# A fused attention-like block and mixture of experts on one core: new order of the opening work, of chunk preparation and of the fetch of results

## The chip, the cores and the metric

The kernel runs on one core of a Trainium2 chip. The metric is the device time of one execution in microseconds (us); the median of several runs is compared.

## The reference, cut to what matters

`x` has 1024 tokens of 256 numbers. A first block sends each token by its id to one of four experts, whose three weight matrices are one and the same 256x256 matrix of `ctx`. A second block has a shared feed-forward part and eight experts, of which each token takes the best two.

```
x = x + ctx_block(layernorm(x), ids, ctx)      # expert = ids // 3125; silu(h@W.T)*(h@W.T) @ W.T
h = layernorm(x)
base = (silu(h@Gb) * (h@Ub)) @ Db              # 256 -> 512 -> 256, every token
w, idx = top_k(softmax(h @ gate_w), 2); w = w / w.sum()
out = sum over e of comb[:, e] * ((silu(h@G[e]) * (h@U[e])) @ D[e])
x = x + out + base
```

## The kernel before, in words

All products are done in float32 accuracy with three matmuls: each operand is split in a high part (rounded to the matmul's type) and a low part (the rest), and lo*hi, hi*lo and hi*hi are added. So each weight chunk of 128x1024 has to be made in two passes: a high part (`high_chunk` on ScalarE or `high_part` on GpSimd) and a low part (`chunk_low` on VectorE or `low_part` on GpSimd). There are 27 chunks, three for each of the shared part (0 to 2) and the eight experts (3 to 26). Raw chunks come into a ring of four slots (`RAW`), so the load of chunk h waits until the low part of chunk h-4 is made. The finished chunks lie in a ring that holds the shared part and five experts; experts six to eight reuse slots and wait until the old expert's tiles are done (`POOL` waits on `f_dn`).

The program is written engine by engine, and each engine works its list in the order of the code. It has these stages.

- Opening: the tokens are sorted by ctx expert, which gives 8 tiles of 128 rows and 3 extra items (-1, -2, -3) for tiles that hold rows of two experts. GpSimd fetches the 11 items with indirect DMAs (`fetch`), in the order of `PAIRS`. SyncE (SP) loads raw chunks and writes zeros to the tail of `rows_done`.
- Ctx pairs: six pairs q run through `norm1`, `x_turn` (transpose), `x_high`/`x_low`, `up`, `silu`/`gated`, `a_turn`, `a_high`/`a_low`, `down`, `add_y`. `add_extra` adds the three extra items to their tiles, whose numbers it loads from a table, and `statistics2` of every pair waits for all three.
- Norms, routing and shared tiles: per pair `statistics2`, `root2` (GpSimd; a power), `norm2`, `norm_turn`, `norm_high`/`norm_low`, `logits`; per group `sum_logits`, `choose`, `ranks`, `slot_rows`, `scatter`. Between these stand the first six tiles of the shared part (`f_up_cols`, `gate`, `f_gated`, `f_turn`, `fa_high`/`fa_low`, `f_down`, `add_shared`). GpSimd's list is: `low_part(2)`, `root2(1)`, chunks 3, 4 and 5 each followed by one `root2`, `root2(5)`, and then 16 scatters of rows to `rows_in`, which is sorted by expert. ScalarE makes the other high parts.
- Tables: from the counts VectorE works out the tile tables (`t_ready`) and where each token's two results will lie (`back`, semaphore `t_back`).
- Routed tiles: 23 tiles (`RT_TILES`) go through `routed`: `f_up_cols(t)`, `fx_turn(t+1)`, `f_down(t-1)`, `f_turn(t)`. 19 of them are used for these inputs; the last expert has three (16 to 18 counted from 0), the one before it two (14 and 15). SP loads the rows of a tile (`load_x`) and stores its result (`store_y`); there is one buffer for each. After the scatters GpSimd waits for `t_back`, makes the low parts of chunks 6 to 17 (their high parts are ScalarE's, with `high_chunk` put between tiles), then issues four loads and makes the chunks 18 to 26 whole. A tile's `f_up_cols` waits until `w_los` shows that the third chunk of its expert has its low part.
- End: the last two shared tiles run after the routed ones. When all used tiles are stored, GpSimd fetches 16 blocks of results (two for each tile of tokens), VectorE adds them (`mix`), and GpSimd writes the 8 tiles to the output with indirect DMAs.

## Time and profile before

| what | us |
|---|---|
| median of 3 runs | 257.11 |
| lowest and highest | 255.33, 258.04 |
| the profiled execution | 256.49 |
| its span, from the first to the last instruction | 254.7 |
| mean granted TensorE clock in it | 0.904 |

Durations below are of the one profiled execution. "Granted clock" is the share of TensorE's full clock (2.4 GHz) that was granted in a stretch; 0.50 is the lower of its two levels (1.2 GHz). In a timeline row stand the start, the busy time, the engine, the line, the operation, its output and inputs, and how many instructions were merged; in brackets how long the engine had been idle before, and what ended that. SPq is SyncE's queue, which issues DMAs.

### The profile page before, as it was taken

The page shows a single profiled execution, that of the slowest core. Times are in us where ns is not written, and L with a number is a line of the kernel's source. Part 1 is how long each engine was busy: PE and PEld are TensorE (multiplying, and loading weights), DVE is VectorE, ACT ScalarE, POOL GpSimd, SP SyncE. Part 2 cuts the span into 40 slices and gives each one's busy share as a digit, 9 for nine tenths or more (in the row PEclk, how much of TensorE's full clock was granted, in tenths as well). Part 3 has the DMA queues.
Part 4 walks back from the last instruction along what each step waited for, and adds up shares of the span by engine and source line. Part 5 has one row for each costly group of instructions (what it writes and reads, how often), then busy time and mean ns, then how long its engine had stood idle before and what let it go on. Part 6 is the DMA issues. An engine that isn't in the chain of part 4 may idle for free.

```text
span 254.7 us, 4639 instructions
## 1 busy us (share of the span) xinstructions
PE 210.2 (82%) x1246; PEld 177.6 (70%) x1247; DVE 109.8 (43%) x304; ACT 98.5 (39%) x190; POOL 153.5 (60%) x132
## 2 busy tenths in 40 slices
PE   6872894889999939993999999996977999999510
PEld 1541893779898828882888878885866988988510
DVE  5845454756867382422025223423130332437820
ACT  2870464245354522253465325343141343344000
POOL 4676030988177739437179799999991000777770
PEclk9997599799999986999599999999797999999855
DMA  6997402022212730754431864344010121444320
GB/s 183 373 266 239 160 1 82 3 90 76 85 63 103 235 117 21 246 211 135 132 124 41 285 215 159 124 144 143 1 62 21 41 62 62 107 127 144 107 95 21
DMA packets 19515, 31.22 MB, mean 123 GB/s; under 512 B 2640, under 2 KB 14672, under 8 KB 19504
## 3 DMA queue, kind: packets, MB, share of 16 engines
q1 hardware_dynamic: 14624, 18.62, 22.5%
q0 software_dynamic: 3744, 11.41, 13.7%
q10 hardware_dynamic: 1136, 1.06, 1.4%
q8 instruction: 6, 0.10, 0.1%
q14 instruction: 5, 0.04, 0.0%
HBM read 22.82 MB, written 8.26 MB: 122 GB/s over the span
## 4 chain that ended last, share of the span: by engine, by line
PE 54%; POOL 18%; DVE 9%; DMA 8%; issue 5%; ACT 3%; DVEq 1%; SPq 1%; POOLq 0%; ACTq 0%
PE ps_up L1111 29%; PE ps_dn L1111 16%; POOL w_lo L438 6%; POOL w_hi L427 6%; PE ps_at L1102 5%; DMA io<-rows_in 4%; DMA xres<-in_x_dram,row_no 3%; PE ps_xT L1102 3%; DVE xres L1063 2%; POOL rows_in L452 2%; POOL out_dram L506 1%; POOL io L406 1%; PE ps_rt L1215 1%; DMA rows_in<-xa,slots 1%; DVE bn L868 1%
## 5 line engine op out<-in xcount | busy, mean ns | idle before, releaser
L438 POOL TENSOR_TENSOR w_lo<-raw,w_hi 128x1024 fp32r<-128x1024 f32 x25 | 59.4, 2386 | 32.2 <-ACT w_hi L520 27.1
L705 DVE TENSOR_TENSOR aT_lo<-ps_at,aT_hi 128x512 fp32r<-128x512 f32 (+1 forms) x37 | 25.2, 682 | 54.6 <-ACT aT_hi L520 54.6
L1111 PE MATMUL ps_up<-w_lo,xT_hi 128*128 (+2 forms) x126 | 43.0, 425 | 6.3 <-POOL w_lo L438 4.9
L1111 PE MATMUL ps_up<-w_hi,xT_lo 128*128 (+2 forms) x126 | 40.0, 401 | 5.1 <-DVE xT_lo L705 5.1
L1111 PE MATMUL ps_up<-w_hi,xT_hi 128*128 (+2 forms) x126 | 39.2, 395 | 0.0
L930 DVE TENSOR_TENSOR hid<-hid,ps_up 128x512 f32<-128x512 f32 x31 | 21.3, 686 | 41.0 <-PE ps_up L1111 40.9
L500 POOL DMA_INDIRECT raw<-rows_done,back x16 | 15.5, 972 | 29.5 <-DMA rows_done<-io 24.9
L1111 PEld LDWEIGHTS ps_up<-w_hi,xT_lo 128*128 128x128 f32 x126 | 25.1, 208 | 10.4 <-DVE xT_lo L705 5.3
L1111 PEld LDWEIGHTS ps_up<-w_lo,xT_hi 128*128 128x128 f32 x126 | 23.4, 209 | 10.8 <-issue 8.1
L1111 PE MATMUL ps_dn<-w_hi,aT_lo 128*128 (+1 forms) x146 | 25.8, 294 | 5.9 <-DVE aT_lo L705 5.9
L427 POOL TENSOR_TENSOR w_hi<-raw,zeros 128x1024 fp32r<-128x1024 f32 x12 | 28.7, 2394 | 1.8 <-DMA raw<-_ffn_expert_gate_up_dram 1.5
L604 ACT ACTIVATE hid<-ps_up 128x512 f32<-128x512 f32 x31 | 18.5, 598 | 27.4 <-PE ps_up L1111 27.3
L1111 PEld LDWEIGHTS ps_up<-w_hi,xT_hi 128*128 128x128 f32 x126 | 25.1, 207 | 4.9
L1111 PE MATMUL ps_dn<-w_lo,aT_hi 128*128 (+1 forms) x146 | 27.8, 307 | 0.8 <-ACT aT_hi L520 0.7
L520 ACT ACTIVATE aT_hi<-ps_at 128x512 fp32r<-128x512 f32 (+1 forms) x37 | 21.9, 591 | 13.4 <-PE ps_at L1102 10.7
L1111 PEld LDWEIGHTS ps_dn<-w_hi,aT_lo 128*128 128x128 f32 x146 | 21.4, 200 | 6.6 <-DVE aT_lo L705 6.6
L520 ACT ACTIVATE xT_hi<-ps_xT 128x256 fp32r<-128x256 f32 (+1 forms) x31 | 13.0, 418 | 33.2 <-PE ps_xT L1102 33.2
L1111 PE MATMUL ps_dn<-w_hi,aT_hi 128*128 (+1 forms) x146 | 25.5, 293 | 0.0
L1102 PE MATMUL ps_at<-ident,hid 128*128 128x128 f32 x146 | 23.9, 289 | 1.2 <-DVE hid L837 0.6
L1111 PEld LDWEIGHTS ps_dn<-w_lo,aT_hi 128*128 128x128 f32 x146 | 21.2, 195 | 2.4 <-ACT aT_hi L520 1.4
L1111 PEld LDWEIGHTS ps_dn<-w_hi,aT_hi 128*128 128x128 f32 x146 | 21.6, 201 | 0.0
L614 ACT ACTIVATE io<-ps_dn 128x256 f32<-128x256 f32 x23 | 8.8, 385 | 31.5 <-PE ps_dn L1111 24.8
(205 smaller groups left out, 281.4 us busy)
## 6 DMA issues: line engine op xcount, KB each, us to landing
raw<-_ffn_expert_gate_up_dram SPq DMA_DIRECT2D x10, 512.0 KB, 3.4
raw<-_ffn_expert_gate_up_dram POOLq DMA_DIRECT2D x6, 512.0 KB, 3.9
io<-rows_in SPq DMA_DIRECT2D x23, 128.0 KB, 2.1
rows_done<-io SPq DMA_DIRECT2D x23, 128.0 KB, 1.7
raw<-n_L_ffn_expert_down_dram SPq DMA_DIRECT2D x5, 512.0 KB, 3.5
raw<-n_L_ffn_expert_down_dram POOLq DMA_DIRECT2D x3, 512.0 KB, 4.2
raw<-in_ctx_dram SPq DMA_DIRECT2D x1, 1024.0 KB, 8.2
raw<-_L_ffn_base_gate_up_dram SPq DMA_DIRECT2D x2, 512.0 KB, 9.4
```

The lines of the kernel that those rows point to most:

```text
L427: g.tensor_tensor(w_hi[:, w:w + CH].rearrange("p (f d) -> p f d", d=D), raw[:, (h % RAW) * CH:(h % RAW + 1) * CH].rearrange("p (f d) -> p ...
L438: g.tensor_tensor(w_lo[:, w:w + CH], raw[:, (h % RAW) * CH:(h % RAW + 1) * CH], w_hi[:, w:w + CH], ALU.subtract).then_inc(w_los, 1)
L452: g.indirect_dma_start(out=xs[:, :], in_=xa[:, i, :], in_offset=None, out_offset=bass.IndirectOffsetOnAxis(ap=slots[:, i, k:k + 1].bitcast ...
L500: g.indirect_dma_start(out=got[:, TOPK * i + k, :], out_offset=None, in_=ys[0:RT_TILES * P, :], in_offset=bass.IndirectOffsetOnAxis(ap=bac ...
L520: a.activation(out, src, ACT.Copy).then_inc(done, 1)
L604: a.activation(hid[:, 0:I], ps_up[:, 0:I], ACT.Silu).then_inc(f_silu, 1)
L614: a.activation(y_out, ps_dn[:, 0:D], ACT.Copy).then_inc(f_y, 1)
L705: v.tensor_tensor(out, src, hi, ALU.subtract).then_inc(done, 1)
L930: v.tensor_tensor(hid[:, 0:I], hid[:, 0:I], ps_up[:, I:GU], ALU.mult).then_inc(f_act, 1)
L1063: v.scalar_tensor_tensor(out=xres[:, i, :], in0=got[:, TOPK * i + k, :], scalar=share[:, k, i:i + 1], in1=xres[:, i, :], op0=ALU.mult, op1 ...
L1102: last = nc.tensor.transpose(dst[:, k * P:(k + 1) * P], src[:, k * P:(k + 1) * P], ident[:, :])
L1111: last = m(dst, lhs(k)[a], rhs(k)[b], start=(n == 0 and k == 0), stop=(n == len(parts) - 1 and k == ks - 1))
```

## The change

GpSimd makes six chunks (2 to 7) whole in the opening, with a `root2` after each from the second on; ScalarE is relieved of the high parts of 2, 6 and 7. So twelve chunks instead of ten are loaded ahead of the routed tiles, and SP's remaining early loads are put one by one between `load_x` calls. The zeros of `rows_done` are written after chunk 7's load instead of before chunk 4's. VectorE loads the three table entries of `add_extra` early and puts other work between the three additions; `x_low(0)` goes ahead of `norm1(1)` and of `chunk_low(0)`. The ctx pairs run further ahead of the norms. `f_down(5)` goes ahead of the first routed tile, with six dummy matmuls (`warm(6)`) behind it, and `fa_low(5)` and `add_shared(5, 5)` go ahead of `fx_low(LEAD)`. GpSimd issues the late loads between low parts. Seven small VectorE instructions after routed tile 17 sort each token's two result positions, so that the lower one is surely of an expert before the last; GpSimd fetches the eight lower ones when the last expert but one is stored, and the other eight at the end. The additions of the results are grouped anew at the end (`MIX`).

```diff
-        POOL_CH = range(3, 6)
-        PAD_CH = 10
+        POOL_CH = range(2, 8)
+        PAD_CH = 12
...
             for h in range(DVE_CH, RAW):
                 load_chunk(h)
-            sp.dma_start(ys[RT_LEAST * P:RT_TILES * P, :].rearrange("(t p) d -> p t d", p=P),
-                         zeros[:, :].unsqueeze(1).to_broadcast([P, RT_TILES - RT_LEAST, D])).then_inc(st_zero, 16)
             for h in range(RAW, PAD_CH):
                 load_chunk(h)
+                if h == RAW + 3:
+                    sp.dma_start(ys[RT_LEAST * P:RT_TILES * P, :].rearrange("(t p) d -> p t d", p=P),
+                                 zeros[:, :].unsqueeze(1).to_broadcast([P, RT_TILES - RT_LEAST, D])).then_inc(st_zero, 16)
...
             load_x(0)
+            load_chunk(PAD_CH)
             for n in range(1, 3):
                 sp.wait_ge(f_xT, n)
                 load_x(n)
-            for h in range(PAD_CH, PAD_CH + RAW):
-                load_chunk(h)
+                load_chunk(PAD_CH + n)
+            load_chunk(PAD_CH + 3)
...
-            for n, some in enumerate(((14, 15), (16,), (17,))):
+            for n in range(EARLY_CH - PAD_CH - RAW):
                 step(n)
-                for h in some:
-                    load_chunk(h)
+                load_chunk(PAD_CH + RAW + n)
...
-            low_part(2)
-            root2(1)
-            for q, h in zip((2, 3, 4), POOL_CH):
+            for n, h in enumerate(POOL_CH):
                 pool.wait_ge(ld_raw[h], 16)
                 high_part(h)
                 low_part(h)
-                root2(q)
-            root2(5)
+                if n >= 1:
+                    root2(n)
             for group in range(len(GROUPS)):
                 scatter(group)
...
-            for h in range(EARLY_CH, EARLY_CH + RAW):
-                load_late(h)
+            for h in range(POOL_CH.stop, EARLY_CH):
+                low_part(h)
+                if h + RAW >= EARLY_CH:
+                    load_late(h + RAW)
...
-            used = pool.value_load(tab_stop[0:1, E - 1:E], min_val=RT_LEAST, max_val=RT_TILES)
             pool.wait_ge(st_zero, 16)
-            pool.wait_ge(f_yst, used * 16)
-            pool.sem_inc(pool_past, 1)
-            for i in range(NT):
-                for k in range(TOPK):
+            pool.wait_ge(t_split, 3)
+            for k in range(TOPK):
+                e = E - TOPK + k
+                used = pool.value_load(tab_stop[0:1, e:e + 1], min_val=e + 1, max_val=RT_TILES)
+                pool.wait_ge(f_yst, used * 16)
+                pool.sem_inc(pool_past, 1)
+                for i in range(NT):
                     g.indirect_dma_start(out=got[:, TOPK * i + k, :], out_offset=None, in_=ys[0:RT_TILES * P, :],
-                                         in_offset=bass.IndirectOffsetOnAxis(ap=back[:, i, k:k + 1].bitcast(U32), axis=0),
+                                         in_offset=bass.IndirectOffsetOnAxis(ap=slots[:, i, k:k + 1].bitcast(U32), axis=0),
...
-            high_chunk(2)
...
-            high_chunk(6)
...
-            high_chunk(7)
...
+            high_chunk(10)
...
+            high_chunk(11)
...
-            CH_BY_TILE = [1, 2, 2, 2, 1]
+            CH_BY_TILE = [2, 2, 1, 1]
...
-            def add_extra():
+            def add_extra(*some):
...
-                for b in range(NX):
-                    at = dve.value_load(tab_t[0:1, b:b + 1], min_val=0, max_val=NT - 1)
-                    rows = xres[:, ds(at, 1), :].rearrange("p a d -> p (a d)")
+                for b in some:
+                    if b > 0:
+                        dve.wait_ge(a_extra, b)
+                    rows = xres[:, ds(extra_at[b], 1), :].rearrange("p a d -> p (a d)")
                     v.tensor_tensor(rows, xe[:, b, :], rows, ALU.add).then_inc(a_extra, 1)
-                    dve.wait_ge(a_extra, b + 1)
...
+            extra_at = [dve.value_load(tab_t[0:1, b:b + 1], min_val=0, max_val=NT - 1) for b in range(NX)]
+            x_low(0)
             norm1(1)
             chunk_low(0)
-            x_low(0)
-            chunk_low(1)
             gated(0)
             x_low(1)
+            chunk_low(1)
...
             add_y(1)
-            add_extra()
+            a_low(2)
+            add_extra(0)
+            gated(3)
+            add_extra(1)
+            x_low(4)
+            add_extra(2)
             statistics2(1)
-            a_low(2)
-            gated(3)
-            x_low(4)
             add_y(2)
...
             v.tensor_tensor(back[:, :, :], slots[:, :, :], move_f[:, :, :], ALU.add).then_inc(t_back, 1)
+            fa_low(5)
+            add_shared(5, 5)
             fx_low(LEAD)
-            fa_low(5)
             f_gated(6)
-            add_shared(5, 5)
...
+            SPLIT = T_R0 + 18
+            with dve.Fori(T_R0 + 1, SPLIT) as t:
                 tile(t)
+            dve.wait_ge(st_rows, 16 * TOPK * NT)
+            chain(v.tensor_tensor(turned, back[:, :, 0], back[:, :, 1], ALU.is_gt))
+            chain(v.tensor_tensor(apart, share[:, 1, :], share[:, 0, :], ALU.subtract))
+            v.tensor_tensor(slots[:, :, 0], back[:, :, 0], back[:, :, 1], ALU.min).then_inc(t_split, 1)
+            v.tensor_tensor(slots[:, :, 1], back[:, :, 0], back[:, :, 1], ALU.max).then_inc(t_split, 1)
+            chain(v.tensor_tensor(apart, apart, turned, ALU.mult))
+            v.tensor_tensor(share[:, 0, :], share[:, 0, :], apart, ALU.add)
+            v.tensor_tensor(share[:, 1, :], share[:, 1, :], apart, ALU.subtract).then_inc(t_split, 1)
+            with dve.Fori(SPLIT, T_R1) as t:
+                tile(t)
-            MIX = [[0, 1, 2], [3, 4], [5], [6, 7]]
+            MIX = [[0, 1, 2], [3, 4, 5], [6, 7], []]
...
             f_down(4, 0, f_add, 4)
+            f_turn(5)
+            f_down(5, 0, f_add, 5)
+            warm(6)
             fx_turn(LEAD)
-            f_turn(5)
```

TensorE's list of the opening is put in the matching order: `down(2)`, `a_turn(3)`, `up(4)`, `x_turn(5)`, `down(3)`, `norm_turn(1)`, `a_turn(4)`, `f_up_cols(0)`, `down(4)`, `logits(1)`, `norm_turn(2)`, `f_turn(0)`, `up(5)`, and so on.

## Rows read from the trace of the kernel before

**Rows 1.** The page's part 1: busy time, share of the span, instructions of each engine.
```profile
PE 210.2 (82%) x1246; PEld 177.6 (70%) x1247; DVE 109.8 (43%) x304; ACT 98.5 (39%) x190; POOL 153.5 (60%) x132
```

**Rows 2.** The chain of waits in order of time: start, us, what.
```profile
13.63 7.81 DMA xres<-in_x_dram,row_no
...
90.14 2.42 DMA rows_in<-xa,slots
```

**Rows 3.** The tile `xres` in the first 45 us: its DMAs' time to landing.
```profile
DMA to landing us min/median/max: 3.4/5.6/7.8
```

**Rows 4.** Timeline of the ctx pairs, TensorE and VectorE.
```profile
21.55 0.41 DVE L827 TENSOR_SCALAR io<-io,scale,shift 128x256 f32<-128x256 f32 x1 [4.54 <-DMA xres<-in_x_dram,row_no]
...
24.28 0.80 PE L1111 MATMUL ps_up<-w_hi,xT_lo 128*128 128x256 f32 x2 [5.08 <-DVE xT_lo L705]
...
38.70 0.42 DVE L851 TENSOR_TENSOR xres<-ps_dn,xres 128x256 f32<-128x256 f32 x1 [0.47 <-ACT io L583]
...
45.15 0.51 PE L1111 MATMUL ps_dn<-w_hi,aT_lo 128*128 x2 [3.89 <-DVE aT_lo L705]
```

**Rows 5.** Timeline of GpSimd (POOL).
```profile
35.54 2.40 POOL L438 TENSOR_TENSOR w_lo<-raw,w_hi 128x1024 fp32r<-128x1024 f32 x1 [11.08 <-ACT w_hi L520]
44.57 0.57 POOL L444 TENSOR_TENSOR rstd<-veps,neg_half 128x1 f32<-128x1 f32 x1 [6.63 <-DVE veps L875]
...
45.37 2.37 POOL L427 TENSOR_TENSOR w_hi<-raw,zeros 128x1024 fp32r<-128x1024 f32 x1
...
51.09 2.41 POOL L427 TENSOR_TENSOR w_hi<-raw,zeros 128x1024 fp32r<-128x1024 f32 x1
...
71.03 1.06 POOL L452 DMA_INDIRECT rows_in<-xa,slots  x1 [0.16 <-issue]
...
95.12 9.38 POOL L438 TENSOR_TENSOR w_lo<-raw,w_hi 128x1024 fp32r<-128x1024 f32 x4 [4.01 <-DVE share L1047]
109.69 2.39 POOL L438 TENSOR_TENSOR w_lo<-raw,w_hi 128x1024 fp32r<-128x1024 f32 x1 [5.19 <-ACT w_hi L520]
...
143.60 2.38 POOL L427 TENSOR_TENSOR w_hi<-raw,zeros 128x1024 fp32r<-128x1024 f32 x1 [1.50 <-DMA raw<-_ffn_expert_gate_up_dram]
...
189.93 2.35 POOL L438 TENSOR_TENSOR w_lo<-raw,w_hi 128x1024 fp32r<-128x1024 f32 x1
217.18 1.03 POOL L500 DMA_INDIRECT raw<-rows_done,back  x1 [24.90 <-DMA rows_done<-io]
...
246.94 0.96 POOL L506 DMA_INDIRECT out_dram<-xres,row_no  x1 [0.30 <-issue]
```

**Rows 6.** Timeline of TensorE, routed tiles: first matmuls of `f_up_cols`, and one `fx_turn`.
```profile
96.98 1.21 PE L1111 MATMUL ps_up<-w_lo,xT_hi 128*128 x2
...
103.34 0.71 PE L1111 MATMUL ps_up<-w_lo,xT_hi 128*128 x2
...
121.41 0.69 PE L1102 MATMUL ps_xT<-ident,io 128*128 128x128 f32 x2 [4.64 <-DMA io<-rows_in]
...
208.62 0.71 PE L1111 MATMUL ps_up<-w_lo,xT_hi 128*128 x2
...
232.85 0.71 PE L1111 MATMUL ps_up<-w_lo,xT_hi 128*128 128x512 f32 x2
```

**Rows 7.** Waits: who waited for whom, us in total, times, longest.
```profile
PE ps_up L1111 <- POOL w_lo L438: 4.9, 2, 2.8
```

**Rows 8.** Stages: stretch, its length, busy time by engine, PEclk, DMA share, GB/s.
```profile
96.00:100.00 4.00, 4.00 (x13) 3.13 (x12) 1.12 (x2) 1.04 (x3) 4.00 (x3) 0.50 0.12 33
121.00:127.00 6.00, 5.59 (x22) 5.19 (x23) 0.42 (x1) 2.69 (x5) 0.89 (x1) 0.50 0.47 136
```

**Rows 9.** Timeline of VectorE at the end: additions of results, last `fa_low`, last `add_shared`.
```profile
237.66 2.83 DVE L1063 SCALAR_TENSOR_TENSOR xres<-raw,share,xres 128x256 f32<-128x256 f32 x6
...
240.41 0.68 DVE L705 TENSOR_TENSOR aT_lo<-ps_at,aT_hi 128x512 fp32r<-128x512 f32 x1
...
243.33 0.42 DVE L934 TENSOR_TENSOR xres<-ps_dn,xres 128x256 f32<-128x256 f32 x1 [0.41 <-PE ps_dn L1111]
```

More of the change, by code:

```diff
@@ L258, in xattn_moe_ffn @@
         t_step, t_ready = sem("t_step"), sem("t_ready")
-        t_back, t_ends, t_to, st_zero = sem("t_back"), sem("t_ends"), sem("t_to"), sem("st_zero")
+        t_back, t_split, t_ends, t_to, st_zero = sem("t_back"), sem("t_split"), sem("t_ends"), sem("t_to"), sem("st_zero")
         st_dummy, st_pad, st_rows = sem("st_dummy"), sem("st_pad"), sem("st_rows")
@@ L350, in step @@
                 store_y(n)
[L352 removed]
+            for n in range(EARLY_CH - PAD_CH - RAW):
                 step(n)
[L354 to L356 removed]
+                load_chunk(PAD_CH + RAW + n)
+            with sp.Fori(EARLY_CH - PAD_CH - RAW, RT_TILES - 3) as n:
                 step(n)
@@ L468, in _ @@
             pool.wait_ge(t_back, 1)
-            for h in range(POOL_CH.stop, EARLY_CH):
-                low_part(h)
             def load_late(h):
@@ L634, in _ @@
             x_high(4)
+            a_high(3)
+            silu(4)
+            x_high(5)
             norm2(1)
             norm_high(1)
-            a_high(3)
+            a_high(4)
             gate(0)
@@ L951, in _ @@
             add_y(1)
-            add_extra()
+            a_low(2)
[4 more added lines that the diff above has]
+            add_extra(2)
             statistics2(1)
-            a_low(2)
-            gated(3)
-            x_low(4)
             add_y(2)
+            a_low(3)
+            gated(4)
+            x_low(5)
             statistics2(2)
             norm_low(1)
-            a_low(3)
             add_y(3)
+            a_low(4)
+            statistics2(3)
             f_gated(0)
+            add_y(4)
             norm_low(2)
-            statistics2(3)
             fa_low(0)
-            gated(4)
-            x_low(5)
+            statistics2(4)
+            gated(5)
+            sum_logits(0)
             add_shared(0, 0)
-            sum_logits(0)
             norm_low(3)
-            a_low(4)
-            gated(5)
             choose(0)
-            add_y(4)
-            statistics2(4)
             a_low(5)
-            slot_rows(0)
+            sum_logits(1)
             f_gated(1)
@@ L980, in _ @@
             statistics2(5)
-            sum_logits(1)
+            choose(1)
+            slot_rows(0)
             norm_low(4)
-            choose(1)
             fa_low(1)
-            slot_rows(1)
             sum_logits(2)
@@ L992, in _ @@
             sum_logits(3)
+            choose(3)
+            v.tensor_tensor(gap[:, :], top8[:, :, 1], top8[:, :, 0], ALU.subtract).then_inc(r_gap, 1)
             f_gated(3)
             slot_rows(2)
-            choose(3)
-            v.tensor_tensor(gap[:, :], top8[:, :, 1], top8[:, :, 0], ALU.subtract).then_inc(r_gap, 1)
             add_shared(2, 2)
@@ L1013, in _ @@
             f_gated(4)
-            add_shared(3, 3)
             chain(v.tensor_tensor_scan(stop_f[:, :], one_f[:, 0:E], til_i[:, :], 0.0, ALU.mult, ALU.add))
@@ L1017, in _ @@
             chain(v.tensor_tensor(start_f[:, :], stop_f[:, :], til_i[:, :], ALU.subtract))
-            fa_low(4)
             starts = start_f[0:1, :].unsqueeze(1).to_broadcast([1, RT_TILES, E])
@@ L1024, in _ @@
             dve.wait_ge(t_step, done[0])
+            add_shared(3, 3)
+            fa_low(4)
             chain(v.tensor_tensor(reach[:, :, :], reach[:, :, :], starts, ALU.mult))
@@ L1294, in _ @@
             down(2)
+            a_turn(3)
+            up(4)
+            x_turn(5)
+            down(3)
             norm_turn(1)
-            a_turn(3)
+            a_turn(4)
             pe.wait_ge(w_los_dve, DVE_CH)
@@ L1303, in _ @@
             f_turn(0)
-            up(4)
-            x_turn(5)
+            up(5)
             logits(2)
-            f_down(0, 0, a_x1, 3)
+            f_down(0, 0, a_x1, 4)
             norm_turn(3)
-            a_turn(4)
-            up(5)
-            logits(3)
-            down(4)
             a_turn(5)
             f_up_cols(1, 0, [0])
-            ranks(0)
+            logits(3)
             f_up_cols(1, 0, [1])
             down(5)
+            ranks(0)
             norm_turn(4)
@@ L1364, in routed @@
                 fx_turn(t + 1)
-                f_down(t - 1, dn_col, *free)
+                if free is not None:
+                    f_down(t - 1, dn_col, *free)
                 f_turn(t)
             load_expert(0)
-            routed(T_R0, 0, 0, (f_add, LEAD - 1))
+            routed(T_R0, 0, 0, None)
             routed(T_R0 + 1, 1, None, (f_add, LEAD))
```

24 lines of the change are left out of this document (11 added, 13 removed).

## The prediction, made before the change was run

> **What bounds the kernel now.** I read the page first, then the chain of waits, then the timelines of the engines that the chain names. The page shows TensorE busy for 82% of the span [rows 1], so it cannot be the whole story: some 45 us are idle, and where TensorE works after an idle stretch the granted clock is only 0.50 [rows 8]. The chain of waits then shows which engine is late where, and it falls into four stages.
>
> First, the ctx pairs. TensorE stands for 5.08 us in `up(0)`, because `x_low(0)` stands in VectorE's list behind `norm1(1)`, which waits 4.54 us for a fetch, and behind `chunk_low(0)`; and later for 3.89 us behind `add_extra` [rows 4]. Second, up to the first routed tile GpSimd is the late one: 16 scatters run without a gap from 71.03, the last begins at 90.14 and lands 2.42 us later, and `f_up_cols` of tile 0 starts at 96.98 [rows 2, 5, 6]. Before that GpSimd idles: 11.08 us ahead of `low_part(2)`, 6.63 us ahead of `root2(1)` [rows 5]. Third, the routed tiles. The last five periods are (232.85 - 208.62) / 5 = 4.85 us each, with TensorE never waiting; but from tile 1 at 103.34 to the last tile at 232.85 there are 23 periods and 129.5 us, where 23 x 4.85 = 111.5 would do [rows 6]. Of the 18.0 us of excess 4.64 are one wait for a tile's rows and 4.9 are two waits for GpSimd's low parts (first tile of each of the last two experts) [rows 6, 7]; most of the rest is the lower clock behind these waits [rows 8]. Fourth, the end: GpSimd's 16 fetches and 8 outputs take 247.90 - 217.18 = 30.7 us nearly without a gap and end last [rows 5].
>
> **The change, stage 1: pairs and norms.** `x_low(0)` no longer waits for the fetch, so `up(0)` goes on 5.0 us earlier. `x_turn(1)` still waits for the fetch of item 0, issued at 13.63, landed at 21.44 [rows 2]. The 0.9 MB of zeros that now leave this stretch shared the DMA engines with it; bounds are the shortest landing of the same tile, 3.4 us [rows 3], that is 17.0, and no gain, 21.4. I take 20. Counting VectorE's and TensorE's lists from there, with the durations of before, `add_y(1)` comes at 33 instead of 38.70 [rows 4]. From `add_y(1)` to `root2(1)` it was 44.57 - 38.70 = 5.9 us [rows 4, 5]. The three additions now stand between other VectorE work that is needed anyway, so this distance hardly shrinks, but TensorE's 3.89 us stall goes. `root2(1)` then comes at 39 (38 to 41.5).
>
> Now GpSimd sets the pace. Chunks 2 and 3 are done by 35, in what was idle time, since GpSimd's fetches end at 35.54 - 11.08 = 24.5 and a chunk takes 2 x 2.4 us [rows 5]; their loads were there early. After `root2(1)` come chunks 4 to 7, each with one `root2`: a chunk and its `root2` took 51.09 - 45.37 = 5.72 us [rows 5]. So scatters start at 39 + 0.8 + 4 x 5.72 = 62.7 instead of 71.03, and each `root2` from the second on waits behind a whole chunk: `norm_turn(3)` to `norm_turn(5)` will wait on GpSimd. That costs nothing as long as the scatters, which are behind the same queue, set the end of the stage. The 16 scatters with their landing took 92.56 - 71.03 = 21.5 us; so rows lie ready at 84.2, 8.3 us earlier, and tile 0 could start at 88.6.
>
> `f_down(5)` now comes ahead of that, and its `fa_low(5)` stands in VectorE's list behind `back`. Before, GpSimd's next low part began right behind `t_back`, at 95.12, 2.6 us after the rows had landed [rows 2, 5]. If the tables keep that distance, `fa_low(5)` (0.7) starts at 86.8, the rest of `f_down(5)` ends near 88, and six dummy matmuls (below 6 x 0.36 = 2.1 by the row of 103.34 [rows 6]) and `fx_turn` follow. The tables may also come earlier. I take tile 0 at 89.9 (88.6 to 91.5). In return tile 0 has no `f_down` beside it and TensorE is not cold; it took 103.34 - 96.98 = 6.4 us, the first matmuls at 1.21 us where 0.71 is usual [rows 6], and I take 5.3. Tile 1 then starts at 95.2 instead of 103.34: **-8.1 us** (-10 to -5).
>
> **Stage 2: routed tiles.** SP's `load_chunk(12)` stands ahead of `load_x(1)` and waits for `low_part(8)`, the first after `t_back`: 86.8 + 2.4 = 89.2, early enough, since tile 1 wants its rows only after tile 0's `f_up_cols`. `load_x(4)` stands behind chunk 16, which waits for `low_part(12)`. That low part needs ScalarE's high part, put behind tile 1: the like one began 109.69 - 103.34 = 6.35 us after tile 1 [rows 5, 6], so it is done at 95.2 + 8.7 = 103.9, and the rows land before tile 3 is through at 107.8. So the wait of 4.64 us goes; left of it 0 to 1.5, taken 0.5.
>
> The low parts: GpSimd has ten to make after `t_back` instead of twelve, and the last of them, chunk 17, is tied to ScalarE behind tile 4: about 23.7 us after tile 1, and with the fourth load issue 24.6. The nine late chunks took 192.28 - 143.60 = 48.7 us [rows 5]. So chunk 26 is ready 73.3 us after tile 1; TensorE reaches tile 16, the first that needs it, 15 x 4.85 = 72.75 us after tile 1. GpSimd is 0.6 us late there and ahead everywhere else (tile 14 wants chunk 23 at 63.1, ready at 58.7). From tile 1 to the last tile: 111.5 + 0.6 + 0.5 = 112.6 instead of 129.5, **-16.9 us** (-18 to -9).
>
> The seven small VectorE instructions lie in VectorE's idle time between two tiles; without that cover they would cost under 2 us once. GpSimd's fetches now wait for them too (`t_split`), with nothing but the end behind them in its list: they are done near 180, while the last expert's last tile (started at 178.8) is stored 13.4 us after its start as before (217.18 against a start of 208.62 - 4.85 [rows 5, 6]), at 192; eight fetches of 1.26 us fit between. ScalarE's three high parts fewer and the later zeros are off the path: nothing.
>
> **Stage 3: the end.** Eight fetches go ahead of the last expert's end, so GpSimd is free some 10 us earlier. But the outputs wait for the additions and for the last shared tile. Between `add_shared` of the last tile but one and the last `fa_low`, VectorE now has five tiles' additions instead of three: 2.83 / 3 = 0.94 us each, so `fa_low` moves from 240.41 to 242.3, counted on before's clock; from it to the end of the last `add_shared` it was 3.3 us [rows 9]; output 7 follows, 1 us: 246.7 instead of 247.90. **-1.2 us** (-2.5 to +1).
>
> **Sum.** The profiled execution took 256.5: 254.7 of span and 1.8 around it. 256.5 - 8.1 - 16.9 - 1.2 = 230.3. It lies 0.6 below the median of the runs, so I say 231. The bounds give 225 to 243; both high ends at once are unlikely.
>
> **Rivals.** (a) VectorE and GpSimd block each other. In the trace of before no VectorE instruction with two inputs from SBUF runs beside a chunk pass of GpSimd; with the change `chunk_low(1)` and the four comparisons and sums of `choose(0)` and `choose(1)` do. If each waits out a pass, it is up to 2.4 us each [rows 5], 12 us, of which 3 to 7 would come through, since the scatters have other work ahead: 236. The Trainium skill, page "SBUF — State Buffer", section "SBUF: two separate sides", says that VectorE instructions with two SBUF inputs and GpSimd instructions that read SBUF take a shared pair of ports by an exclusive lock and that the loser blocks for the whole instruction; by that rule this case is the true one, and no row here tests it. (b) Weights stay late. If ScalarE's high parts or the late loads hold GpSimd up by 2 us more, TensorE idles at tiles 14 and 16 again and comes back at 0.50: half of the 18 us stays, 239. Against it stands that chunks 6 and 7 and the late loads come earlier. (c) The end gives its whole 10 us, if additions run before the last tile: about 222. VectorE's list speaks against it. (d) Slower: TensorE stays at its lower clock for long stretches, as it did in 96 to 100 and 121 to 127 [rows 8], because the new list makes it wait for GpSimd's `root2` chain in the opening and a little at every tile. The same two matmuls took 1.21 instead of 0.71 there [rows 6], so a tile would take 4.85 x 1.7 = 8.2, 3.4 more; from 8 such tiles the whole gain is gone, with 12 it is 271 (231 + 40). Only idle stretches of some us were followed by that clock, which speaks against it. (e) It doesn't do what it says: GpSimd's chunks keep `root2(5)` at 71, and the supply is no better: 255.
>
> **How the numbers follow.** The forecast (225 to 235) 0.62, (a) 0.11, (b) 0.15, (c) 0.04, (d) 0.04, (e) 0.04. The range 225 to 240 holds the forecast and (a) and (b). One per cent, 2.6 us, is about what a measurement of this kernel can tell from no change. Faster by more: 0.92; within it 0.04; slower 0.04.
>
> **What would show it.** Right: first scatter near 63; tile 0 near 90; no wait over 1 us for `rows_in` or for `w_lo` in the routed tiles and 4.85 us per tile throughout; chunk 26 within 2 us of tile 16; fetches in two blocks of eight, the second begun when the last expert's tile is stored; last output bound by `add_shared`. Wrong: a scatter start after 66 says that stage 1 is mis-sized, and then the time of `root2(1)` tells whether the pairs or the chunks were late; VectorE instructions longer or later beside chunk passes say (a); waits on `w_lo` with a clock of 0.50 behind them say (b).

## The result, and the profile after

The changed kernel took 241.16 us as the median of four runs (237.01 to 243.76) where the kernel before took 256.87; the ratio is 0.931 (0.924 to 0.938), so it is faster, by some 18 us. A second set of six runs gave 242.0 us and a ratio of 0.943 (0.938 to 0.947). The ratios leave out runs over 1.5% above the fastest of their kernel, two of the first four here, so they are not exactly the quotients of the medians. The forecast was 231 us, with a range of 225 to 240: the sign and most of the gain came, and 8 to 11 us of the forecast gain are missing. By its ratio the first set is at 239 us, just inside the range; the median of its four runs is 1.2 us outside, and the second set 2.0 us.

The profiled execution took 237.01 us, 235.0 of it span, and was the fastest of its set; its opening is not the usual one, as the second set will show. Its stages, against the kernel before:

| | before | forecast | after |
|---|---|---|---|
| tile 1 begins (stage 1) | 103.34 [rows 6] | 95.2 (-8.1) | 100.32 (-3.0) |
| tile 1 to the last tile (stage 2) | 129.5 [rows 6] | 112.6 (-16.9) | 113.35 (-16.2) |
| last tile to the end of the last output (stage 3) | 15.05 [rows 5, 6] | (-1.2) | 14.46 (-0.6) |

The page, part 1: busy time, share of the span, instructions.

```profile
PE 203.9 (87%) x1252; PEld 172.5 (73%) x1253; DVE 115.8 (49%) x311; ACT 96.5 (41%) x187; POOL 161.0 (69%) x135
```

TensorE is busy for 6 us less than in [rows 1] with six matmuls more, so it ran less at the low clock (the mean granted clock is 0.954, before 0.904). VectorE is busy for 6 us more. Seven small instructions more don't cost that; some of its instructions have become longer. Its timeline (start, us, what, times, idle before and who ended it) shows which:

```profile
23.76 1.22 DVE L706 TENSOR_TENSOR w_lo<-raw,w_hi 128x1024 fp32r<-128x1024 f32 x1
24.89 3.46 DVE L828 TENSOR_SCALAR xa<-xres,scale,shift 128x256 f32<-128x256 f32 x2
28.27 0.68 DVE L706 TENSOR_TENSOR aT_lo<-ps_at,aT_hi 128x512 fp32r<-128x512 f32 x1
...
30.07 0.72 DVE L828 TENSOR_SCALAR xa<-xres,scale,shift 128x256 f32<-128x256 f32 x1
...
36.28 0.43 DVE L852 TENSOR_TENSOR xres<-ps_dn,xres 128x256 f32<-128x256 f32 x1 [0.43 <-ACT io L585]
...
57.92 0.16 DVE L900 CAST pick<-top_at 128x6 f32<-128x6 uint32 x1
58.12 1.02 DVE L902 TENSOR_TENSOR hot_e<-iota,pick 128x48 f32<-128x48 f32 x1
...
62.41 2.39 DVE L900 CAST pick<-top_at 128x4 f32<-128x4 uint32 x1
...
65.50 0.68 DVE L706 TENSOR_TENSOR xT_lo<-ps_x,xT_hi 128x512 fp32r<-128x512 f32 x1
...
86.90 0.69 DVE L706 TENSOR_TENSOR aT_lo<-ps_at,aT_hi 128x512 fp32r<-128x512 f32 x1 [2.09 <-ACT aT_hi L522]
...
218.48 4.66 DVE L1068 SCALAR_TENSOR_TENSOR xres<-raw,share,xres 128x256 f32<-128x256 f32 x10
...
225.98 0.42 DVE L935 TENSOR_TENSOR xres<-ps_dn,xres 128x256 f32<-128x256 f32 x1 [2.23 <-PE ps_dn L1131]
```

The two norms of `norm1(3)` at 24.89 took 0.73 us together in the kernel before; here they take 3.46. The cast `pick` of `choose(1)` took 0.17 and takes 2.39; `hot_e` took 0.21 and takes 1.02. Now lay GpSimd's timeline beside it:

```profile
20.83 2.15 POOL L407 DMA_INDIRECT xres<-in_x_dram,row_no  x1 [0.31 <-issue]
...
25.82 2.37 POOL L428 TENSOR_TENSOR w_hi<-raw,zeros 128x1024 fp32r<-128x1024 f32 x1
...
41.95 0.57 POOL L445 TENSOR_TENSOR rstd<-veps,neg_half 128x1 f32<-128x1 f32 x1 [6.45 <-DVE veps L876]
...
56.70 2.38 POOL L439 TENSOR_TENSOR w_lo<-raw,w_hi 128x1024 fp32r<-128x1024 f32 x1
...
62.40 2.37 POOL L439 TENSOR_TENSOR w_lo<-raw,w_hi 128x1024 fp32r<-128x1024 f32 x1
...
65.88 1.06 POOL L453 DMA_INDIRECT rows_in<-xa,slots  x1 [0.33 <-DVE slots L917]
...
86.39 0.96 POOL L453 DMA_INDIRECT rows_in<-xa,slots  x1 [0.30 <-issue]
...
125.81 2.40 POOL L428 TENSOR_TENSOR w_hi<-raw,zeros 128x1024 fp32r<-128x1024 f32 x1 [0.51 <-issue]
...
172.20 2.38 POOL L439 TENSOR_TENSOR w_lo<-raw,w_hi 128x1024 fp32r<-128x1024 f32 x1
186.35 1.03 POOL L502 DMA_INDIRECT raw<-rows_done,slots  x1 [11.77 <-issue]
...
227.18 0.95 POOL L508 DMA_INDIRECT out_dram<-xres,row_no  x1 [2.46 <-DVE xres L935]
```

Each of the long VectorE instructions ends within 0.2 us of a chunk pass of GpSimd: 28.35 beside 28.19, 59.14 beside 59.08, 64.80 beside 64.77. The record of the second norm begins at 25.21, 0.6 us before the pass; GpSimd was still issuing its last fetch then. VectorE's instructions that read PSUM, such as `aT_lo` at 28.27, beside the next pass, keep their 0.68. What this does to TensorE is seen in its timeline:

```profile
29.00 0.80 PE L1131 MATMUL ps_dn<-w_hi,aT_lo 128*128 128x256 f32 x2 [2.29 <-DVE aT_lo L706]
...
66.24 0.39 PE L1235 MATMUL ps_rt<-gate_parts,xT_lo 128*128 128x16 f32 x2 [2.46 <-DVE xT_lo L706]
...
67.26 1.20 PE L1131 MATMUL ps_up<-w_lo,x_hi 128*128 128x512 f32 x2
...
96.05 0.72 PE L1131 MATMUL ps_up<-w_lo,xT_hi 128*128 x2 [0.75 <-ACT xT_hi L522]
...
100.32 0.71 PE L1131 MATMUL ps_up<-w_lo,xT_hi 128*128 x2
...
174.88 0.72 PE L1131 MATMUL ps_up<-w_lo,xT_hi 128*128 x2 [0.94 <-POOL w_lo L439]
...
213.67 0.71 PE L1131 MATMUL ps_up<-w_lo,xT_hi 128*128 128x512 f32 x2
```

`down(0)` and `logits(4)` wait 2.29 and 2.46 us, each for a low part that stood behind a held VectorE instruction; behind both waits the clock is low (0.76 on average from 29 to 36, 0.50 from 67.2 to 72.6), as a window around the second shows (stretch, length, busy time by engine, PEclk, DMA share, GB/s). The routed tiles, 120 to 180, run at full clock.

```profile
66.00:80.00 14.00, 13.76 (x80) 12.24 (x81) 6.92 (x31) 3.31 (x6) 9.61 (x11) 0.76 0.34 121
...
120.00:180.00 60.00, 59.06 (x367) 52.26 (x366) 21.02 (x36) 24.39 (x50) 50.95 (x27) 1.00 0.37 119
```

So the theory is: **GpSimd's six chunks lie in GpSimd's idle time, but not in VectorE's**; while a pass runs, VectorE's elementwise instructions that work on SBUF alone wait for its end. Its rivals: the opening is late because ids and fetches land when they land; tile 0 is set by ScalarE's queue and the tables; stage 1 is late for the clock alone.

### The profile page after: what moved, and what is told of

It is laid out like the page before. It is cut to its first block, busy times and chain, and to the rows that moved or that the text cites. A ratio compares the mean times of both kernels' runs of the same rounds, so it can differ in the third digit from the quotient of the medians.

```text
span 235.0 us, 4680 instructions
## 1 busy us (share of the span) xinstructions
PE 203.9 (87%) x1252; PEld 172.5 (73%) x1253; DVE 115.8 (49%) x311; ACT 96.5 (41%) x187; POOL 161.0 (69%) x135
## 4 chain that ended last, share of the span: by engine, by line
PE 38%; POOL 31%; DVE 14%; issue 6%; ACT 3%; DMA 3%; ACTq 1%; DVEq 1%; POOLq 1%; SPq 0%
PE ps_up L1131 19%; POOL w_lo L439 14%; POOL w_hi L428 11%; PE ps_dn L1131 11%; PE ps_at L1122 3%; POOL raw L470 2%; DVE xres L1068 2%; DMA io<-rows_in 1%; DVE xa L828 1%; PE ps_xT L1122 1%; POOL io L407 1%; DMA ids<-in_itok_BxS_dram 1%; DVE aT_lo L706 1%; DVE pick L900 1%; PE ps_rt L1235 1%
## 5 line engine op out<-in xcount | busy, mean ns | idle before, releaser
L1131 PE MATMUL ps_up<-w_lo,xT_hi 128*128 (+2 forms) x126 | 39.9, 398 | 3.4 <-ACT xT_hi L522 1.5
L1131 PE MATMUL ps_up<-w_hi,xT_lo 128*128 (+2 forms) x126 | 36.8, 373 | 0.5 <-DVE xT_lo L706 0.5
L1131 PE MATMUL ps_up<-w_hi,xT_hi 128*128 (+2 forms) x126 | 36.7, 373 | 0.0
L428 POOL TENSOR_TENSOR w_hi<-raw,zeros 128x1024 fp32r<-128x1024 f32 x15 | 35.9, 2396 | 0.8 <-issue 0.7
L502 POOL DMA_INDIRECT raw<-rows_done,slots x16 | 15.3, 956 | 17.9 <-issue 16.0
L1131 PEld LDWEIGHTS ps_up<-w_lo,xT_hi 128*128 128x128 f32 x126 | 21.3, 191 | 7.3 <-issue 4.9
L1131 PEld LDWEIGHTS ps_up<-w_hi,xT_lo 128*128 128x128 f32 x126 | 22.9, 188 | 4.9 <-DVE xT_lo L706 0.7
L1131 PEld LDWEIGHTS ps_up<-w_hi,xT_hi 128*128 128x128 f32 x126 | 22.9, 188 | 4.4
L1122 PE MATMUL ps_at<-ident,hid 128*128 128x128 f32 x146 | 22.7, 278 | 2.7 <-DVE hid L931 1.7
L453 POOL DMA_INDIRECT rows_in<-xa,slots x16 | 15.6, 972 | 6.2 <-issue 4.0
```

The source lines that it names most:

```text
L428: g.tensor_tensor(w_hi[:, w:w + CH].rearrange("p (f d) -> p f d", d=D), raw[:, (h % RAW) * CH:(h % RAW + 1) * CH].rearrange("p (f d) -> p ...
L453: g.indirect_dma_start(out=xs[:, :], in_=xa[:, i, :], in_offset=None, out_offset=bass.IndirectOffsetOnAxis(ap=slots[:, i, k:k + 1].bitcast ...
L502: g.indirect_dma_start(out=got[:, TOPK * i + k, :], out_offset=None, in_=ys[0:RT_TILES * P, :], in_offset=bass.IndirectOffsetOnAxis(ap=slo ...
L1122: last = nc.tensor.transpose(dst[:, k * P:(k + 1) * P], src[:, k * P:(k + 1) * P], ident[:, :])
L1131: last = m(dst, lhs(k)[a], rhs(k)[b], start=(n == 0 and k == 0), stop=(n == len(parts) - 1 and k == ks - 1))
```

## The experiments

**The lock by itself, in the kernel before.**

```diff
+            g.tensor_tensor(w_lo[... 4 * CH columns, filled later ...], nothing, nothing,
+                            ALU.subtract).then_inc(one_pass, 1)
+            pool.wait_ge(one_pass, 1)
             low_part(2)
```

> The kernel before with one thing added: in GpSimd's idle time behind its fetches (24.5 to 35.5) it makes one elementwise pass of 128x4096, zeros minus zeros, into a part of w_lo that is written later anyway. Lock theory: the pass lasts about 9.6 us, and norm1(3) of VectorE, which stood at 28.91 with 0.73 us, ends with it near 34.5 to 35; aT_lo, hid and xT_lo, which read PSUM, keep 0.69; add_y(1) moves from 38.70 to 43 or 44 and the time grows by 3 to 5 us (ratio 1.012 to 1.02). Rival (the two only share bandwidth): norm1(3) takes at most 1.5 us, add_y(1) moves by less than 1 us and the ratio is 0.998 to 1.004.

Measured: ratio 1.021 (1.012 to 1.029), 261.7 us. VectorE's timeline, and GpSimd's:

```profile
27.41 0.69 DVE L711 TENSOR_TENSOR xT_lo<-ps_xT,xT_hi 128x512 fp32r<-128x512 f32 x1 [0.17 <-ACT xT_hi L526]
28.02 4.81 DVE L833 TENSOR_SCALAR xa<-xres,scale,shift 128x256 f32<-128x256 f32 x2
```

```profile
25.33 7.02 POOL L459 TENSOR_TENSOR w_lo<-zeros 128x4096 fp32r<-128x4096 f32 x1
```

The pass was shorter than expected, 7.02 us, and ended at 32.35; `norm1(3)`, ready at 28.02, stood until then and ended at 32.83, 4.81 us where 0.73 is usual. `hid` at 26.56 and `xT_lo` at 27.41, each with a PSUM input, ran inside the pass and took 0.69. Sharing of bandwidth is out; this is a lock that is held for a whole instruction. The step behind it was expected wrongly: `add_y(1)` came at 39.77, 1.1 us later and not 4 to 5, as VectorE's list had slack there. In the profile the span grows by 2.5 us; that the ratio says 2%, some 5 us, this one trace doesn't account for. The Trainium skill, page "SBUF — State Buffer", section "SBUF: two separate sides", says that a VectorE instruction in a two-port mode, which TENSOR_SCALAR can enter, or with two SBUF inputs contends with GpSimd for one shared pair of ports, by an exclusive lock, and that the loser blocks for the whole instruction. By that rule this trace agrees, with 4.81 against 0.73.

**The changed kernel again, as a mark for its set.** No edit.

> The changed kernel unchanged, as the common mark of this set. If the lock theory is right, its runs fall into two groups: where VectorE's chunk_low(1) (128x1024, SBUF only) comes ahead of GpSimd's first pass the opening is that of the profiled run (add_y(1) at 36.3, time 237), where the pass comes first chunk_low(1) takes 4.1 us and norm1(3) 4.8 us, add_y(1) comes at 40 to 42 and the time is 240 to 244. Rival (clock alone): add_y(1) stays near 36.3 in a profile of either group.

Measured: 242.0 us (240.32 to 243.34), ratio 0.943. All six runs lie in the upper group, and the profile is that of the upper group; VectorE's timeline and GpSimd's:

```profile
25.26 4.06 DVE L706 TENSOR_TENSOR w_lo<-raw,w_hi 128x1024 fp32r<-128x1024 f32 x1
29.24 4.77 DVE L828 TENSOR_SCALAR xa<-xres,scale,shift 128x256 f32<-128x256 f32 x2
...
41.87 0.42 DVE L852 TENSOR_TENSOR xres<-ps_dn,xres 128x256 f32<-128x256 f32 x1 [0.43 <-ACT io L585]
```

```profile
25.84 2.39 POOL L428 TENSOR_TENSOR w_hi<-raw,zeros 128x1024 fp32r<-128x1024 f32 x1
28.30 3.21 POOL L439 TENSOR_TENSOR w_lo<-raw,w_hi 128x1024 fp32r<-128x1024 f32 x1
```

TensorE's first matmuls of tile 1:

```profile
105.86 0.72 PE L1131 MATMUL ps_up<-w_lo,xT_hi 128*128 x2
```

Here `chunk_low(1)` came too late as well: in the profiled run of the first set it was through when GpSimd's first pass began at 25.82, here it began at 25.26 and took 4.06. The pass at 28.30 let it through first (3.21 us instead of 2.4), and the two norms behind it then took 4.77 us, until GpSimd's third pass ended at 33.86. `add_y(1)` comes at 41.87, later than before the change (38.70 [rows 4]), the first scatter at 71.43 and tile 1 at 105.86: in such a run stage 1 loses 2.5 us instead of gaining 8.1, and the whole gain is stage 2's. Which of the two a run gets is a race of a microsecond or so, and the early opening is the rare one: of the five profiles in which GpSimd's first pass is not held, only the first has it. There a fetch of GpSimd took 2.15 us (the row of 20.83 above), so its first pass began 2.06 us after `chunk_low(1)`. In three profiles below (`choose_later`, `exp_later`, `pads_6`) the like fetch took 1.0, the pass began 0.64 or 0.65 us after the recorded start of `chunk_low(1)`, and that took 4.12. In this one the fetch was long again (2.14), but `chunk_low(1)` began 4.1 us behind it instead of 2.9. That the clock alone makes the difference is out: `add_y(1)` did not stay.

**GpSimd's first pass held until the five norms are written.**

```diff
+            pool.wait_ge(a_xn_dve, 5)
             for n, h in enumerate(POOL_CH):
```

> The changed kernel, with GpSimd's first chunk pass held until VectorE's five norms of the ctx pairs are written. Lock theory (a VectorE instruction that only touches SBUF waits out a chunk pass of GpSimd): the second norm1(3) falls from 3.14 us to 0.4, TensorE's wait of 2.29 us ahead of down(0) goes, add_y(1) comes at 33 to 34 instead of 36.28, root2(1) at 39 to 40 instead of 41.95, the first scatter at 63 to 64 instead of 65.88; the ratio to the kernel before goes from 0.931 to 0.925 (1.5 us). Rival (the opening is late because the token ids and fetches land when they land): add_y(1) stays within 0.5 us of 36.3 and the ratio within 0.003 of 0.931.

Measured: 236.2 us, ratio 0.915 (0.906 to 0.924). VectorE's timeline:

```profile
24.93 0.73 DVE L829 TENSOR_SCALAR xa<-xres,scale,shift 128x256 f32<-128x256 f32 x2
...
32.61 0.42 DVE L853 TENSOR_TENSOR xres<-ps_dn,xres 128x256 f32<-128x256 f32 x1 [0.43 <-ACT io L586]
...
34.60 2.58 DVE L864 TENSOR_TENSOR xres<-io,xres 128x256 f32 x1
37.11 0.67 DVE L839 TENSOR_TENSOR hid<-hid,ps_up 128x512 f32<-128x512 f32 x1
37.71 1.98 DVE L864 TENSOR_TENSOR xres<-io,xres 128x256 f32 x1
```

The norms have their 0.73 back and `add_y(1)` comes at 32.61, as the lock theory says; that the fetches set it is out. But `root2(1)` came at 41.70, not at 39 to 40: the passes, moved to 29.7 to 39.4, now met the additions of `add_extra` (2.58 and 1.98 us instead of 0.41), three SBUF tiles and no PSUM. The collision had only moved. The time fell all the same: its four runs lie between 234.5 and 238.1, below the 240.3 to 243.3 of the changed kernel's second set, as the late opening is gone; tile 1 begins at 100.12, no earlier than the 100.32 of the changed kernel's early profile.

**`choose(1)` behind the low part that TensorE waits for.**

```diff
-            choose(1)
-            slot_rows(0)
             norm_low(4)
             fa_low(1)
+            slot_rows(0)
+            choose(1)
```

> The changed kernel, with VectorE's choose(1) put behind norm_low(4), fa_low(1) and slot_rows(0). Lock theory: norm_low(4) no longer stands behind a cast that waits out a pass (2.39 us); TensorE's wait of 2.46 us in logits(4) goes and the six stretches at 1.05 us behind it fall to 0.63; the first row of the tables (ends_i) comes at 76 to 77 instead of 81.28, the last scatter at 84 to 85 instead of 86.39, tile 0 at 92 to 93 instead of 96.05; ratio 0.915 to 0.92 (3 to 4 us under the changed kernel). Rival (tile 0 is set by the rows and by ScalarE's Exp with its pads, not by TensorE's list): ends_i moves, tile 0 by less than 1 us, ratio 0.928 or more.

Measured: 236.2 us, ratio 0.917 (0.909 to 0.925), the expected size. VectorE's first row of the tables, and TensorE's tile 0:

```profile
81.27 0.14 DVE L1013 CAST ends_i<-ps_ct 1x8 int32<-1x8 f32 x1
```

```profile
97.02 0.72 PE L1131 MATMUL ps_up<-w_lo,xT_hi 128*128 x2 [0.76 <-POOL w_lo L439]
```

The times of day missed: the profiled run had the late opening (`add_y(1)` at 42.02), so the first row of the tables came at 81.27 and tile 0 at 97.02. Against the changed kernel with the same opening (86.80 and 101.59) that is 5.5 and 4.6 us earlier; the wait of 2.46 us in `logits(4)` and the low clock behind it are gone. Measured so, the rival, under 1 us, is out, and the wait is gone as the lock theory says.

**ScalarE's high part ahead of the pads and the Exp.**

```diff
+            fa_high(4)
-            act.wait_ge(r_gap, 1)
-            a.activation(egap[:, :], gap[:, :], ACT.Exp).then_inc(r_exp, 1)
             act.wait_ge(t_ends, 1)
             ... four pads ...
-            fa_high(4)
             gate(5)
+            act.wait_ge(r_gap, 1)
+            a.activation(egap[:, :], gap[:, :], ACT.Exp).then_inc(r_exp, 1)
```

> The changed kernel, with ScalarE's fa_high(4) ahead of the four pads, and gate(5) ahead of the Exp. Theory that the table chain sets tile 0: VectorE's 2.09 us wait ahead of fa_low(4) goes, tab_row is written at 87 instead of 89.2, f_down(5) starts at 89 instead of 91.24, tile 0 at 94 instead of 96.05; ratio 0.923 (2 us). Rival (rows set it: last scatter at 86.39, landing 2.4 us, then the load): tile 0 moves by less than 0.7 us, ratio 0.928 to 0.931.

Measured: 242.5 us, ratio 0.943 (0.935 to 0.950): no gain against the changed kernel's second set, and neither expected time met. Its profile has the late opening (`add_y(1)` at 40.49). The wait of 2.09 us ahead of `fa_low(4)` did go, but the four pads took ScalarE's queue for 4.02 us, and now they held `gate(5)`, which came at 92.31, and VectorE's `f_gated(5)` waited 2.75 us for it. The order was wrong, not yet the idea that the queue costs something.

**Six of the eight pads on SP.**

```diff
-        SP_PADS = 4
+        SP_PADS = 6
```

> The changed kernel with six of the eight pads issued by SP and two by ScalarE instead of four and four. Theory that ScalarE's queue sets tile 0: fa_high(4), which stood behind 4 pads until 86.27, runs as soon as its turn is through (near 84.2), the 2.1 us wait of VectorE ahead of fa_low(4) goes, tab_row comes at 87 instead of 89.2, SP is through its pads at 88.2, ahead of the landing of the last scatter (88.8); tile 0 1.5 to 2 us earlier, time 1.5 to 2 us under the changed kernel of the same set. Rival (f_down(5) and the rows are late anyway): less than 0.7 us.

Measured: 239.55 us, ratio 0.934 (0.930 to 0.937), 2.4 us under the changed kernel of the same set. VectorE's 2.09 us of waiting ahead of `fa_low(4)` are gone. Its profile has the late opening too; tile 0 is 2.2 us earlier there, at 99.35, of which the opening (`add_y(1)` at 40.63) accounts for 1.2, so by this trace the pads are worth 1.0.

**Both collisions apart.** GpSimd's first pass held until `norm1(3)` is written (`a_xn_dve` at 4), so that the passes are through before most of `add_extra`, and `choose(1)` moved as above.

> The changed kernel with both collisions taken apart: GpSimd's first pass held until norm1(3) is written (not norm1(5)), and choose(1) behind norm_low(4), fa_low(1) and slot_rows(0). Lock theory: chunk_low(1) 1.22 us and norm1(3) 0.73 us in every run, add_y(1) at 32.5 to 34, no wait of 2.46 us in logits(4), tile 0 at 91 to 93; time 232 to 234, 5 to 7 us under the changed kernel of the same set, and its runs lie within 2 us of each other. Rival (tile 0 is set by ScalarE's pads and the table chain): add_y(1) moves as said, tile 0 stays at 95 to 96, time 236 to 237.

Measured: 230.16 us (229.05 to 232.54), ratio 0.897 (0.894 to 0.901): 11.8 us under the changed kernel of the same set, where 5 to 7 were expected. VectorE's timeline, and the window in which the changed kernel's clock was 0.76:

```profile
25.92 0.73 DVE L829 TENSOR_SCALAR xa<-xres,scale,shift 128x256 f32<-128x256 f32 x2
```

```profile
66.00:80.00 14.00, 14.00 (x109) 12.28 (x108) 9.56 (x41) 6.45 (x10) 10.62 (x12) 1.00 0.37 127
```

From the first to the last of the six matmul steps behind `logits(4)` TensorE needs 64.85 to 67.76 = 2.91 us, where the changed kernel needed 67.26 to 72.53 = 5.27: the low clock had cost 2.4 us on top of the wait of 2.46. Tile 0 begins at 91.30, tile 1 at 95.74. The rival's tile 0 at 95 to 96 is out. `add_y(1)` came at 34.61, just outside the expected 32.5 to 34, as collisions are left (`norm1(5)` still took 2.02, a sum of `choose(0)` 2.28): TensorE waits 1.02 us behind the second.

**Collisions apart and six pads on SP.**

> Both edits together: collisions apart and six pads on SP. If the two causes are separate, the gains add: tile 0 at 88 to 90, time 230 to 232, 7 to 9 us under the changed kernel of the same set and close to the forecast of 231. If they share cover (the pads held VectorE only because TensorE's list was late), it is within 1 us of the kernel with the collisions apart.

Measured: 229.79 us (228.31 to 230.84), ratio 0.895 (0.891 to 0.899), the fastest of this study and 12.2 us under the changed kernel's 242.0. It is not told apart from the kernel with the collisions apart: the two gains share cover. GpSimd's timeline, and TensorE's:

```profile
38.85 0.57 POOL L445 TENSOR_TENSOR rstd<-veps,neg_half 128x1 f32<-128x1 f32 x1 [3.23 <-DVE veps L877]
...
62.65 1.06 POOL L453 DMA_INDIRECT rows_in<-xa,slots  x1 [0.17 <-issue]
```

```profile
86.97 0.44 PE L1123 MATMUL ps_xT<-ident,io 128*128 128x128 f32 x2 [1.73 <-DMA io<-rows_in]
```

`root2(1)` at 38.85 and the first scatter at 62.65 are the forecast's 39 and 62.7. Now the rows are the last to come, 1.73 us after `f_down(5)` and the dummies are through; tile 1 begins at 93.74.

The next four take single parts of the change out of this fastest kernel, or try to mend it.

**The supply of weights undone.** GpSimd makes chunks 3 to 5 again, ten chunks are loaded ahead, high parts and loads stand as before:

```diff
-        POOL_CH = range(2, 8)
-        PAD_CH = 12
+        POOL_CH = range(3, 6)
+        PAD_CH = 10
```

> The best kernel so far with the change's supply of weights undone: GpSimd makes chunks 3 to 5 only, ten chunks are loaded ahead and not twelve, ScalarE's high parts and the chunk loads stand where they stood before; the order of pairs and the fetches stay. Theory of the forecast (late weights and rows cost stage 2 some 17 us): TensorE waits for w_lo and rows_in in the routed tiles, with the granted clock at 0.50 behind these waits; 8 to 16 us slower, ratio 0.925 to 0.955. Rival (the opening gives the gain, the supply follows it): no wait over 1 us, under 2 us slower.

Measured: 247.9 us, ratio 0.961 (0.955 to 0.968): 0.066 more than the fastest kernel, 17.0 us, a little over the expected 8 to 16. Tile 1 begins at 94.39, the last tile 130.8 us later instead of 112.85. TensorE's timeline in the routed tiles, and a window behind one of the waits:

```profile
104.57 0.44 PE L1125 MATMUL ps_xT<-ident,io 128*128 128x128 f32 x2 [2.37 <-DMA io<-rows_in]
...
114.78 0.44 PE L1125 MATMUL ps_xT<-ident,io 128*128 128x128 f32 x2 [3.29 <-DMA io<-rows_in]
...
184.91 1.21 PE L1134 MATMUL ps_up<-w_lo,xT_hi 128*128 x2 [4.43 <-POOL w_lo L439]
```

```profile
184.90:190.00 5.10, 5.09 (x19) 4.16 (x20) 0.55 (x1) 0.94 (x2) 0.00 (x0) 0.68 0.00 0
```

The waits of [rows 6, 7] are back, for rows and for `w_lo`, and the low clock behind them. What is left of the gain, 0.961, is the early opening: tile 1 begins 9 us before the 103.34 of [rows 6], and from there the routed tiles are no faster than the 129.5 us of before. The opening is not earlier with fewer chunks either: the first scatter comes at 62.95 for 62.65, since GpSimd now waits 2.48 us for VectorE's `slots`.

**Only the spacing of the loads undone.**

```diff
             load_x(0)
-            load_chunk(PAD_CH)
             ... load_x(1), load_x(2), then the four chunks; chunks 16 and 17 together behind step(0)
```

> The best kernel so far with only the spacing of the chunk loads undone: four chunks behind load_x(2), chunks 16 and 17 together behind the first step. Theory (load_x(4) stands behind chunk 17, which waits for GpSimd's low part of chunk 13): one wait for rows_in of 2 to 4 us near tile 4, a low clock behind it, 2 to 5 us slower, ratio 0.905 to 0.915. Rival (with twelve chunks ahead the order of the loads no longer matters): no wait over 1 us, within 1 us.

Measured: 234.1 us, ratio 0.910 (0.904 to 0.915), 3.8 us slower. TensorE's timeline has one new wait, at the place that was named:

```profile
105.31 0.44 PE L1123 MATMUL ps_xT<-ident,io 128*128 128x128 f32 x2 [2.56 <-DMA io<-rows_in]
```

**The fetches by item again.** The pool's two rounds of fetches, VectorE's seven instructions and the spread of the additions as in the kernel before.

> The best kernel so far (collisions apart, six pads on SP; ratio 0.895) with the change's third part undone: the results fetched by item, all after the last expert's last tile, and the additions spread 3, 2, 1, 2 again. Theory of the forecast (the fetches run ahead, but the outputs then wait for VectorE's additions): 1.2 us slower (0 to 2.5), ratio 0.90. Rival (the end gives back the whole 10 us of eight fetches): 8 to 10 us slower, ratio 0.93.

Measured: 230.9 us, ratio 0.896 (0.890 to 0.902), no difference that the times can tell. In the profiles the way from the last tile to the end of the last output is 15.0 us against 14.5. The rival's 8 to 10 us are out.

**More dummy matmuls ahead of tile 0.**

```diff
-            warm(6)
+            warm(14)
```

> The best kernel so far with 14 dummy matmuls ahead of tile 0 instead of six. In its trace TensorE waits 1.73 us for tile 0's rows after the six, and the first matmuls of tile 0 then come at 1.05 instead of 0.62. If a busy TensorE keeps the clock: the wait falls to under 0.4 us (the rows land no earlier), those matmuls come at 0.62, 1 to 1.5 us faster, ratio 0.89. Rival (the dummies only replace the wait): within 0.5 us; if they outlast the landing of the rows, up to 0.5 us slower.

Measured: 230.8 us, ratio 0.894 (0.889 to 0.899), no difference. The clock was kept (the matmuls of tile 0 came at 0.62), but the fourteen dummies took 4.70 us and outlasted the rows. That what they gave and what they took cancel is argued from this one trace, not shown.

## Why the prediction was right, and where it was wrong

**What bounds the kernel, and stage 2: right, in place and size.** -16.9 was forecast; the profile gives -16.2, undoing the supply 17.0. The one wait that was left at tile 16 is there (0.94 for 0.6); chunk 26 was ready at 174.58, 74.3 us after tile 1 for the 73.3 worked out, and the nine late chunks took 172.20 + 2.38 - 125.81 = 48.8 us, as in [rows 5]. The wait for rows is gone, and the spacing of the loads is what removes it: 3.8 us without it. Rivals (b) and (e) are out, though in the second set's profile the scatters did begin at 71.43, the half of (e) that concerns the opening.

**Stage 3: right in mechanism, half in size.** -0.6 for -1.2; the last output waits 2.46 us for `add_shared`, behind ten additions, as forecast. The fetches go in two blocks, from 186.35 and from 198.10, and their early half gives the end nothing else. Rival (c) is out.

**Stage 1: mis-sized, -3.0 for -8.1, and +2.5 in the runs of the second set.** This is the term that failed, and with it the sum: 6.7 us lie between 230.3 and the profiled 237.01, 5.1 of them here. That the first set's ratio still falls inside the range is luck: it rests on the profiled run with its rare early opening. The failed step is "Chunks 2 and 3 are done by 35, in what was idle time", with VectorE's list counted "with the durations of before". GpSimd's idle time was free of charge only where VectorE had no such instruction. Rival (a) was the true case, and it got a chance of 0.11 and a price of 3 to 7 us, where 11.8 were to be had. Its condition was too narrow in two ways. It looked for instructions with two inputs from SBUF; `norm1`, with one, was held too, for 2.7 us. And it let most of the delay be hidden by the scatters; but a held instruction delays everything behind it in VectorE's list, low parts for TensorE too, and TensorE came back from both such waits at the low clock, 2.4 us more for `logits(4)` alone. The prediction had said that a scatter start after 66 means a mis-sized stage 1; it was 65.88 in one profile and 71.43 in the other. With the collisions apart and the pads moved, the steps come out as counted: `add_y(1)` 32.98 for 33, `root2(1)` 38.85 for 39, scatters from 62.65 for 62.7, tile 1 at 93.74 for 95.2, time 229.8 for 231.

**What the sum left out besides.** ScalarE's pads stood ahead of `fa_high(4)`, and so VectorE's tables stood for 2.09 us. The prediction followed VectorE's and GpSimd's lists to tile 0, not ScalarE's. Moving two pads to SP gave 2.4 us in the times, of which the trace puts 1.0 to the pads, and nothing that can be told once the collisions are apart. Tile 0, without an `f_down` beside it, took 4.3 us for the 5.3 taken; in the fastest kernel, where the clock was 0.50 behind the wait for rows (its first matmuls took 1.22), it took 5.6. The bounds of the three stages add up to 226 to 243.5, where the prediction wrote 225 to 243; nothing hangs on it.

**Rival (d)**, slower by the low clock, had its mechanism in the opening, not in the routed tiles, which ran at 1.00. It stayed far from deciding.

What stays open: why the cast of `pick` was held with four columns (two tiles of tokens) and not with six (three tiles), and why a VectorE instruction is held whose record begins 0.6 us before GpSimd's pass. In all five such cases GpSimd's last fetch issue was still running at that start. Neither was tried by itself.

## What to carry to other kernels

Idle time of GpSimd is not free while VectorE works on SBUF alone: before putting passes there, list VectorE's instructions of that stretch by whether an input comes from PSUM, and what waits behind those that have none. If passes must lie there, order the two (a semaphore that starts the first pass behind the instructions that matter, or the critical low part ahead of the one that may be held), and check that the collision has not only moved. When work is moved between queues, follow every list to the meeting point, that of the engine which the change barely touches too.
